# Graph network on one core: 24 gathers ahead of the table's scatters, and bias and row weights on other engines in the last round

**Trace summary.** The page is one execution under the profiler, slowest core; times in us unless marked ns, Lnnn a source line. Parts: engine busy times, 40 slices in busy tenths (PEclk is TensorE's granted clock), DMA queues, the critical chain, the costliest instruction groups (busy, mean ns, idle before and its releaser), DMA issues.

```text
span 2664.7 us, 57449 instructions
## 1 busy us (share of the span) xinstructions
PE 2427.0 (91%) x14763; PEld 1763.5 (66%) x14763; DVE 2162.5 (81%) x9010; ACT 1996.6 (75%) x5479; POOL 1826.6 (69%) x1785
## 2 busy tenths in 40 slices
PE   3999569999999999999999788789999999999991
PEld 1666347777777777767777566567777677776661
DVE  6888469999999999969999676668888688887881
ACT  2999558888888888877767576677888756567990
POOL 0777777777777777627774777646665376777776
PEclk9999879999999999999999888989999999999995
DMA  2222236666666666547887689957777555673331
GB/s 54 74 80 81 51 96 169 170 175 173 173 172 170 169 173 176 161 140 206 233 230 194 190 235 295 297 165 229 222 228 227 157 151 162 195 202 124 121 109 51
DMA packets 517485, 445.08 MB, mean 167 GB/s; under 512 B 69115, under 2 KB 419572, under 8 KB 517159
## 3 DMA queue, kind: packets, MB, share of 16 engines
q1 hardware_dynamic: 458982, 351.95, 45.0%
q0 software_dynamic: 56448, 88.86, 12.7%
q10 hardware_dynamic: 1728, 0.59, 0.1%
HBM read 228.60 MB, written 214.16 MB: 166 GB/s over the span
## 4 chain that ended last, share of the span: by engine, by line
PE 66%; POOL 18%; issue 8%; DVE 2%; DMA 2%; SPq 2%; ACT 2%; POOLq 1%; ACTq 0%; DVEq 0%
PE bank L279 12%; POOL node_table L862 8%; PE bank L428 5%; POOL out L862 5%; PE bank L295 5%; POOL ring L856 5%; PE bank L542 4%; PE bank L414 4%; PE bank L917 4%; PE bank L497 4%; PE bank L404 4%; PE bank L1450 4%; PE bank L515 4%; PE bank L1451 3%; PE bank L980 3%
## 5 line engine op out<-in xcount | busy, mean ns | idle before, releaser
L856 POOL DMA_INDIRECT ring<-table,edge_i x784 | 805.7, 1028 | 470.4 <-issue 269.9
L279 PE MATMUL bank<-ident,buf 128*128 128x128 f32 x3136 | 440.6, 279 | 89.7 <-DVE n_nm L522 48.9
L279 PEld LDWEIGHTS bank<-ident,buf 128*128 128x128 f32 x3136 | 365.0, 143 | 198.3 <-issue 187.2
L856 POOL DMA_INDIRECT ring<-x,edge_i x392 | 392.0, 1000 | 119.4 <-issue 119.4
L479 ACT ACTIVATE buf<-ring,n_shift,n_rs 128x128 f32<-128x128 f32 x784 | 322.1, 492 | 1.2 <-DVE n_shift L471 1.2
L386 ACT ACTIVATE buf<-ring,n_shift,n_rs 128x128 f32<-128x128 f32 x784 | 321.4, 486 | 0.4 <-DVE n_shift L378 0.4
L862 POOL DMA_INDIRECT node_table<-edge_t,edge_i x196 | 202.3, 1032 | 118.9 <-DVE edge_t L790 59.5
L908 DVE TENSOR_TENSOR_SCAN buf<-seg_ring,buf,bank 128x512 f32<-128x512 bf16 x192 | 244.2, 1272 | 39.5 <-PE bank L279 15.6
L856 POOL DMA_INDIRECT e_pg<-node_table,edge_i x196 | 221.7, 1131 | 59.7 <-issue 59.7
L515 PEld LDWEIGHTS bank<-ones_col,buf 128*128 128x128 f32 x1568 | 202.0, 194 | 71.3 <-issue 63.9
L428 PE MATMUL bank<-w_gcn,buf 128*128 128x128 f32 x1568 | 230.7, 291 | 0.0
(11 more groups left out here) (177 smaller groups left out, 5580.8 us busy)
## 6 DMA issues: line engine op xcount, KB each, us to landing
table<-ring SPq DMA_DIRECT2D x370, 256.0 KB, 3.6
ring<-x SPq DMA_DIRECT2D x196, 256.0 KB
out<-ring SPq DMA_DIRECT2D x196, 256.0 KB
seg_ring<-segment_rows SPq DMA_DIRECT2D x245, 128.0 KB
ring<-table SPq DMA_DIRECT2D x76, 256.0 KB
x_dst<-ring SPq DMA_DIRECT2D x49, 256.0 KB, 2.9
ring<-table,edge_i POOLq DMA_INDIRECT x784
ring<-x_dst SPq DMA_DIRECT2D x49, 256.0 KB, 5.8
```

The source lines that it names most:

```text
L279: last = pe.transpose(to[:, j * P:(j + 1) * P], rows[:, j, :], ident[:, :])
L856: pool.indirect_dma_start(out=to[:, c.s, j, :], out_offset=None, in_=from_, in_offset=index_of(k, c, j), bounds_check=limit.register, oob_ ...
```

**Starting point.**

| | us |
|---|---|
| median of 3 runs | 2670.15 |
| the profiled execution, its own time | 2666.52 |
| its span | 2664.7 |
| TensorE busy, share of the span | 2427.0 (91%) |
| VectorE | 2162.5 (81%) |
| ScalarE | 1996.6 (75%) |
| GpSimd | 1826.6 (69%) |

**Task.**

```python
h = relu(layernorm(x))
for W, b in ((W1, b1), (W2, b2), (W3, b3)):        # self loops added, so deg >= 1
    h = relu(segment_sum((h @ W)[src] * dinv[src] * dinv[dst], dst) + b)
x = x + h
h = relu(layernorm(x))
feat  = relu(h @ W_pool + b_pool)
neigh = segment_max(feat[src] * w, dst)            # w = edge_weight / sum of edge_weight per dst
h1    = relu(l2_normalize(h @ W1_self + neigh @ W1_neigh + b1))
neigh2 = segment_sum(h1[src] * w, dst) / max(deg, 1)
x = x + relu(h1 @ W2_self + neigh2 @ W2_neigh + b2)
```

**Patch.**

- Loads: `dst` by SyncE first, `src` and `edge_weight` by ScalarE's queue; the bias loads and the splitting of biases come later.
- The columns of `src` and `dst` are transposed and copied first; GpSimd then gathers `xd` and `xs` of the first three edge groups (24 indirect DMAs), and only then scatters the table. The other columns are made in two further steps.
- Node groups by stage: table 40 to 42, last 28 to 26. Round 2, which has no node groups, goes from 32 to 29 units; its edge groups need 29.
- Scratch rows of the table stage lie in other buffers, so that the rings of `xs` and `xd` are free.
- Round 4: ScalarE multiplies the gathered rows by their weights in place of VectorE; the bias matmul (3x128 by 3x512) goes, and VectorE adds the bias to the product, into `junk`, ahead of the residual.

```diff
+        def first_gathers_ahead(pool, limit):
+            pool.wait_ge(p_tables, 1)
+            for c in turns()[0:GATHERED_AHEAD]:
+                first_gather_xd(pool, c, limit)
+                first_gather_xs(pool, c, limit)
...
         def table_pool(pool):
             prep_pool(pool)
             const_pool(pool)
+            first_gathers_ahead(pool, Limit(pool, x))
             limit = Limit(pool, node_table)
-            pool.wait_ge(p_tables, 1)
+            pool.wait_ge(p_tables, 2)
...
         def table_dve(dve):
-            const_dve(dve)
             prep_segments(dve)
...
-            units(0, 3, part, unit)
+            run(part, unit, 2)
             prep_between(dve)
-            units(3, 4, part, unit)
+            const_dve(dve)
             prep_degrees(dve)
+            run(part, unit, 3, 2)
+            prep_tables(dve)
+            run(part, unit, 5, 3)
+            prep_weights(dve)
+            run(part, unit, 6, 5)
             prep_factors(dve)
-            units(4, 5, part, unit)
-            prep_tables(dve)
...
         def prep_segments(dve):
...
+            dve.tensor_copy(q_out[:, 0, :], q_int[:, 0, :])
+            dve.tensor_scalar(q_out[:, 1, :], d, float(N - 1), None, ALU.min).then_inc(p_q, 1)
...
             last.then_inc(p_ends, 1)
+            dve.wait_ge(p_T, 4)
+            copy_columns(dve, 0, 1).then_inc(p_tables, 1)
...
             for c in turns():
-                first_gather_xd(pool, c, limit)
-                first_gather_xs(pool, c, limit)
+                if c.g >= GATHERED_AHEAD:
+                    first_gather_xd(pool, c, limit)
+                    first_gather_xs(pool, c, limit)
...
-        UNITS = {"table": 40, "first": 52, 1: 28, 2: 32, 3: 28, 4: 28, "last": 28}
+        UNITS = {"table": 42, "first": 52, 1: 28, 2: 29, 3: 28, 4: 28, "last": 26}
...
+        def round_weigh_act(act, c, factor):
+            act.wait_ge(xs_in[c.s], due(xs_in[c.s], FOUR * (c.r + 1)))
+            if (count := due(F["TB"], c.n(2))) is not None:
+                act.wait_ge(F["TB"], count)
+            for j in range(TILES):
+                last = act.activation(e_w[c.s % 2][:, j, :], xs_ring[:, c.s, j, :], ACT.Copy,
+                                      scale=edge_f[:, factor, bass.ds(c.g * TILES + j, 1)])
...
         def round4_out(pe, c):
-            if (count := due(F["xx"], c.n(2))) is not None:
-                pe.wait_ge(F["xx"], count)
-            both_rows(pe, c, second_bank(c), "self2", "neigh2", "two")
+            if (count := due(F["v"], c.n(2))) is not None:
+                pe.wait_ge(F["v"], count)
+            both_rows(pe, c, second_bank(c), "self2", "neigh2", None)
...
+        def round4_bias(dve, c):
+            dve.wait_ge(F["mU"], due(F["mU"], c.n(0)))
...
+            dve.tensor_tensor(junk[:, :, :], tiles(second_bank(c)[:, :]),
+                              bias_two[:, :].unsqueeze(1).broadcast_to([P, TILES, P]), ALU.add).then_inc(F["v"], 1)
         def round4_fin(dve, c):
...
-            dve.scalar_tensor_tensor(out=flat(result(c)), in0=second_bank(c)[:, :], scalar=0.0,
+            dve.scalar_tensor_tensor(out=flat(result(c)), in0=cols(junk), scalar=0.0,
```

More of the change, by code:

```diff
@@ L33, with __init__, unit, run @@
 class Unit:
-    def __init__(self, i, u, n, mult):
-        self.i, self.u, self.n, self.mult = i, u, n, mult
+    def __init__(self, u, n, mult):
+        self.u, self.n, self.mult = u, n, mult
     def at(self, lag, half=0):
[L41 to L45, removed]
-class Part:
[L52 to L72, removed]
-    for u in range(first, end):
[L75 to L82, removed]
+        g = self.mult * (self.u - lag) + half
+        return [Turn(g, g // RING, g % RING)] if 0 <= g < self.n else []
+NO_GROUPS = Unit(0, 0, 0)
+class Part:
+    def __init__(self, n, mult, where=None, shift=0):
+        self.n, self.mult, self.where, self.shift = n, mult, where, shift
+    def unit(self, u):
+        if self.where is None:
+            return Unit(u + self.shift, self.n, self.mult)
+        if u not in self.where:
+            return NO_GROUPS
+        return Unit(self.where.index(u) + self.shift, self.n, self.mult)
+def run(parts, program, end, first=0):
+    for u in range(first, end):
+        program(*(part.unit(u) for part in parts))
 def gnn_kernel(nc, x, src, dst, edge_weight, W, B, out):
@@ L181, in gnn_kernel @@
         kept = sb("kept", [P, KEPT, TILES, P])
-        lent_so_far = [0, 0]
+        free = ([cols(buf[k]) for k in range(1, 11)]
+                + [ring[k][:, :, :, :].rearrange("p s j d -> p (s j d)") for k in range(2, 7)])
+        lent_of = [0] * len(free)
         def lent(rows, n):
[L186 to L191, removed]
+            for k, room in enumerate(free):
+                if lent_of[k] + n <= (ROWS if k < 10 else RING * ROWS):
+                    at = lent_of[k]
+                    lent_of[k] += n
+                    return room[0:rows, at:at + n]
+            assert False
         def lent_parts(rows, k, n):
@@ L620, in prep_pool, with rows_and_rest, load_whole @@
             pool.iota(own_i[:, :], pattern=[[P, ET]], base=EP, channel_multiplier=1).then_inc(p_set, 1)
+        def rows_and_rest(array):
+            return (array[0:CF * CW].rearrange("(r c) -> r c", c=CW),
+                    array[CF * CW:E].rearrange("(a c) -> a c", a=1))
+        def load_whole(engine, to, array):
+            full, rest = rows_and_rest(array)
+            engine.dma_start(to[0:CF, :], full).then_inc(p_load, 16)
+            engine.dma_start(to[CF:CR, 0:CT], rest).then_inc(p_load, 16)
         def prep_loads(sp):
             sp.wait_ge(p_set, N_SET)
[L624 to L632, removed]
+            load_whole(sp, q_int[:, 1, :], dst)
+            full, rest = rows_and_rest(dst)
+            sp.dma_start(q_ends[1:CR, 0:1], full[:, CW - 1:CW], allow_slow_non_contiguous=True).then_inc(p_load, 16)
+            sp.dma_start(q_ends[0:CF - 1, 1:2], full[1:CF, 0:1], allow_slow_non_contiguous=True).then_inc(p_load, 16)
+            sp.dma_start(q_ends[CF - 1:CF, 1:2], rest[:, 0:1], allow_slow_non_contiguous=True).then_inc(p_load, 16)
             whole = dst[0:(EG - 1) * ROWS].rearrange("(a g r) -> a g r", a=1, r=ROWS)
@@ L635, in prep_loads, with prep_loads_act @@
             sp.dma_start(q_need[:, EG - 1:EG], dst[E - 1:E].rearrange("(a r) -> a r", a=1)).then_inc(p_load, 16)
+        def prep_loads_act(act):
+            act.wait_ge(p_set, N_SET)
+            load_whole(act, q_int[:, 0, :], src)
+            load_whole(act, Q["w"][:, :], edge_weight)
         def zero_parts():
@@ L737, in prep_degrees @@
         def prep_degrees(dve):
-            w = Q["w"][:, :]
             dve.wait_ge(p_in, 48)
-            for k, (name, whole) in enumerate((("cnt", "pm"), ("ws", "pm"), ("cntR", "pmR"), ("wsR", "pmR"))):
+            for k, (name, whole) in ((0, ("cnt", "pm")), (2, ("cntR", "pmR"))):
                 last = dve.scalar_tensor_tensor(out=Q[name][:, :], in0=Q[whole][:, :], scalar=q_in[:, k:k + 1],
@@ L744, in prep_degrees, with prep_weights @@
             dve.tensor_tensor(Q["deg"][:, :], Q["cnt"][:, :], Q["cntR"][:, :], ALU.add).then_inc(p_deg, 1)
+            for k, (name, whole) in ((1, ("ws", "pm")), (3, ("wsR", "pmR"))):
+                last = dve.scalar_tensor_tensor(out=Q[name][:, :], in0=Q[whole][:, :], scalar=q_in[:, k:k + 1],
+                                                in1=Q[name][:, :], op0=ALU.mult, op1=ALU.add)
+            dve.wait_ge(p_act, 1)
+            settled(dve, dve.reciprocal(Q["y"][:, :], Q["sd"][:, :]))
+            settled(dve, dve.tensor_tensor(Q["y2"][:, :], Q["y"][:, :], Q["y"][:, :], ALU.mult))
+            settled(dve, dve.tensor_tensor(Q["y3"][:, :], Q["y2"][:, :], Q["deg"][:, :], ALU.mult))
+            settled(dve, dve.tensor_scalar(Q["y2"][:, :], Q["y3"][:, :], -0.5, 1.5, ALU.mult, ALU.add))
+            dve.tensor_tensor(q_out[:, 4, :], Q["y"][:, :], Q["y2"][:, :], ALU.mult).then_inc(p_q, 1)
+        def prep_weights(dve):
+            w = Q["w"][:, :]
+            dve.wait_ge(p_q, 2)
             settled(dve, dve.tensor_tensor(Q["y3"][:, :], Q["ws"][:, :], Q["wsR"][:, :], ALU.add))
@@ L775, in prep_factors, with copy_columns @@
                     rest = q_rest[:, k, :]
-        def prep_tables(dve):
-            dve.wait_ge(p_T, 14)
-            for a in range(7):
+        def copy_columns(dve, *rows):
+            for a in rows:
                 for k in range(2):
@@ L785, in prep_tables, with prep_more_tables @@
                     if a < 3:
-                        dve.tensor_copy(edge_i[:, a, k::2], col)
+                        last = dve.tensor_copy(edge_i[:, a, k::2], col)
                     else:
-                        dve.tensor_copy(edge_f[:, (WEIGHT, DINV, D2L, MEAN)[a - 3], k::2], col)
+                        last = dve.tensor_copy(edge_f[:, (WEIGHT, DINV, D2L, MEAN)[a - 3], k::2], col)
                     if a == 4:
```

(178 more changed lines are left out.)

10 lines of the change are left out of this document (1 added, 9 removed).

**Predicted.** GpSimd was taken to bound the head and TensorE the last round. The head's 19 us (9 from earlier scatters, 10 from eight gathers) plus round 4's 13 us made 32 us: 2638 us, range 2624 to 2654.

**Outcome.** New time over old: 0.988, so faster.

The kernel after takes 2639.25 us (median of 4 runs, 2636.73 to 2640.73), the one before 2670.77 us (median of 4, 2669.71 to 2673.36): ratio 0.988, 95% interval 0.9862 to 0.9897, so 31.5 us faster, or 27 to 37. The profiled execution of after took 2639.24 us, with a span of 2637.3. That of before took 2666.52, less than any timed run of it, so the two traces lie only 27.4 us apart.

A forecast was written before the change was run, and what follows sets the result against it.

The forecast's parts named there:

- The pace of the head: Head: GpSimd's back-to-back scatters and first gathers set the pace, and TensorE stands 35.19 us before 340.44.
- Two more node groups fit into TensorE's idle time: Table stage: two node groups added there fit where TensorE was idle, so the head's 19 us stay.
- Scatters start 9 us sooner: Head: loads complete near 14 us, index columns near 23, the 24 gathers end near 55; scatters start some 9 us sooner.
- Eight gathers no longer stand before the node-table gathers, 10 us: Head, behind the scatters: the first group's eight gathers no longer precede the node-table gathers, 10 us more.
- Round 4: Last round: TensorE loses two bias products, 0.6 us a unit; 0.55 us kept over some 23 units, 13 us.
- ScalarE: Round 4: eight more instructions at 0.42 us, 3.4 us, make it 10.5 of 11.4 us busy; expected to keep up.
- The strongest way to the other side: Round 4: ScalarE delays the node chain, unit 13 us or more, costing 25 us; head gains only 15: 2680 us; slower 0.04.
- The end: Closing scatters: they start after the last round's last gathers and so gain all of its 13 us.

The follow-up runs named there:

- The head alone: The kernel after, with round 4's weighing and bias put back as before: 2647.43 us, ratio 0.9908 to the kernel before.
- round 4 alone: The kernel before, with only round 4's weighing and bias changed as in after: 2656.43 us, ratio 0.9943 to the kernel before.

**Why the prediction was right, and where its sum was not.**

The measured 2639.25 us lies 1 us from the predicted 2638. The main causes of the 31.5 us gained: the head of the kernel gives 20 us (the last unit of the stage "first" starts at 1120.73 us in place of 1140.73), and round 4 gives 13.9 us (23 units of 11.40 us in place of 12.01), because the bias products left TensorE. Round 4 was forecast rightly; the head came out right by luck, by errors that cancelled.

The head is the stage "table", in which GpSimd scatters 196 times into the node table in HBM, and the start of the stage "first", which gathers from that table. A node group is 512 rows without edges, work that can be put into nearly any stage.

**The pace of the head.** Forecast: GpSimd's queue of scatters and gathers sets it, with TensorE idle for 35 us. True of the kernel before. After the change it is TensorE: it works without a gap from 100 to 325 us (224.99 of 225.00 us busy) and has node groups until 336, while the first gather from the node table is issued at 325.

**"Two more node groups fit into TensorE's idle time": the step that failed.** With those two groups put back into the last stage the kernel took 2629.67 us, 9.6 less, and "first" ended 8.7 us sooner. The idle time they were to fill had gone, for two reasons. GpSimd was ready 12 us sooner, and the node groups themselves fell back: in the first 100 us TensorE is busy 38.55 us, before it was 53.36. The 24 gathers are not the reason for that, as without them it is 38.47; what is left is the new order of the preparation. One hold-up is in the trace: VectorE waits 4.08 us until 94.91 us for a load of `x`, which SyncE issues at 90.78, behind 21 DMAs of preparation. In the last stage, where the groups were taken from, nothing is gained: TensorE was done 43 us before the scatters even with them.

**"Scatters start 9 us sooner": mis-sized.** They start 5.3 us sooner (59.42 against 64.70). The loads were to complete near 14 us; they did at 20.20 (before 20.87). Spreading them over two queues did not speed them up: from 5 to 12 us both queues together moved 24 GB/s, as the one queue did before from 14 to 19 us. One load of 4 bytes a row held SyncE's queue for 6.48 us, one of 1 KB a row ScalarE's for 7.02, and VectorE's wait for the loads, which count on one semaphore, ended 6.7 us after the last of SyncE's was issued. The 24 gathers cost what was said, 32 us in GpSimd's idle time, and cost the scatters 4.65 us: without them these start at 54.77.

**"Eight gathers no longer stand before the node-table gathers, 10 us": mis-sized too.** Before, 10.8 us lie between the end of the last scatter (326.42) and the first gather from the node table (337.19). After, it is 2.9, in which GpSimd waits for the last scatters to land; the forecast put that wait at nothing. The scatters also took 1.3 us longer (263.0 against 261.7). So the first gather from the node table comes 11.9 us sooner, not 19.

**Left out: how slowly the stage "first" got under way.** In the kernel before, 74.1 us pass from the first node-table gather to TensorE's second full unit. After the change it is 66.6, 7.5 less. With the 11.9 that makes 19.4 of the 20 us. Before, the units ahead of the first two full ones take 19.8 and 19.1 us in place of 16.2, with GpSimd fetching the rows of each group by 12 gathers just ahead of it, and TensorE runs partly at the lower clock: granted clock 0.56 of full speed in the 35.4 us in which it stood, 0.83 in the 71 us after them, and 16 transposes take 3.65 us in place of 1.94 (a ratio of 1.9, nearly that of the levels 1.2 and 2.4 GHz). How much of the slow units is the clock and how much the wait for rows was not separated. The Trainium skill, "TensorE: Matmul & The Clock Gate", section "What's actually happening", says that the default state is throttled and that activity releases the throttle; the trace agrees, 0.56 with the engine idle and 1.00 in the steady units. With the rows of three groups in place, and 40 node groups in the table stage and not 42, the same stretch takes 59.3 us, with 16.2 us from the first full unit on; with 42 and no gathers ahead it is 72.0. So the change without its two node groups is worth 14.8 us in that start and 13.9 in a sooner first gather from the node table: 28.7, of which the two node groups cost 8.7. That is the 20.

**Round 4.** Forecast: 0.6 us a unit from two bias products of 0.31 us each, 0.55 of it kept over 23 units, 13 us. Measured: 0.61 a unit, 13.9 us. With the bias off TensorE but the weighing left on VectorE the unit is 11.52 us; with the weighing on ScalarE but the bias on TensorE it stays at 12.01. So the bias product is the cause, and the weighing only keeps VectorE (97% busy with both) out of the way, for the last 0.12 us.

**ScalarE.** Forecast 10.5 of 11.4 us busy, measured 9.37. The mis-sized term is the eight instructions, taken at the mean of all (0.42 us each, 3.4 us): ScalarE's busy time grew by 2.2 us, from 7.14, as four of them in a row take 1.27 us. The strongest way to the other side, ScalarE delaying the node chain, therefore did not come near: in a unit of 11.40 us TensorE's matmuls stand for 0.09 us, and its weight loads wait 0.28 us for ScalarE.

**The end.** Forecast: the closing scatters start after round 4's last gathers and hand on all of its gain. So they do: first scatter 27.6 us sooner, end 27.4, and 259 us from first to last in both.

**What stays open.** In the two traces round 2 gives back 6.4 us. In other runs it took 302.6 us with before's instructions up to there and 299.0 with after's, so this spread is there without the change. Whether the change adds a microsecond or two to it is not settled. The head alone gained 23.3 us and round 4 alone 14.3, together 37.6 where both gained 31.5; the intervals allow for that difference, and it was not pursued. What the new order of loads and preparation is worth without the 24 gathers and the two node groups was not measured.

**What to carry to other kernels.**

Idle time seen before a change is not a place to put work once the same change removes its cause: ask again which engine ends the stage last, and take work only from a stage in which it cost something. Prefetch into a queue's idle time can pay where a pipeline starts, even if it delays what stands behind it: without the 24 gathers the scatters began 4.65 us sooner, but the stage "first" ended 8.2 us later. Moving work off an engine is worth its length only on the engine that fills the unit (0.61 us a unit for the bias on TensorE, none for the weighing on VectorE).

**What the runs showed of the hardware.**

- An ACTIVATE of 128x128 from SBUF with only a per-row scale takes 400 ns in the mean in round 4, one with a per-row scale and bias 489 to 492 ns. The Trainium skill, "ScalarE: Activation LUTs", section "What ACT_TABLE_LOAD costs", says that each such pointer operand adds some 93 ns; the trace agrees, with 89 to 92.
- A bias product over three rows (3x128 by 3x512, bf16) holds TensorE for 0.31 us from its start to the next matmul's, and without two of them the unit is 0.61 us shorter.
- Two queues did not load faster than one: loads of 97 rows of 1 KB moved 24 GB/s over SyncE's and ScalarE's queues together, and 24 GB/s over SyncE's alone.
- Round 2, in which gathers, the gaps between them and loads make up most of the chain that ended last (GpSimd's gathers alone 35% of it in after), varied by 6.5 us between executions, while the end of "first" varied by 2.3 us over the four traces with the same head.
